# Masks on VectorE in slices, other openings of the sixteen-head layers, and TensorE products that nobody reads

**Profile.** One profiled execution on the slowest core, in us unless ns is written; L12 is line 12 of the kernel. 1 busy time (PEld: TensorE's weight loads), 2 busy tenths in 40 slices (PEclk: granted clock), 3 DMA queues, 4 the chain that ended last, 5 costly groups with the idle time before them and its releaser, 6 DMA issues. The chain is left out here.

```text
span 2118.3 us, 47822 instructions
## 1 busy us (share of the span) xinstructions
PE 1625.2 (77%) x16999; PEld 1035.5 (49%) x17006; DVE 1533.1 (72%) x3583; ACT 1184.3 (56%) x2294; POOL 230.8 (11%) x176
## 2 busy tenths in 40 slices
PE   3575999999999877704799979996339939999555
PEld 2453655555555455302466645664228815665323
DVE  6867777777777754877777758986639966666678
ACT  1345555555555432685577737784229826666376
POOL 4603000000000000000000000000746620000000
PEclk8776999999999975757899959997569969999755
DMA  6139500000000010000100200000112230000000
GB/s 239 59 83 200 89 2 0 0 0 0 0 0 0 13 48 14 1 0 0 53 12 12 86 1 2 3 2 2 50 55 79 76 103 11 11 7 7 1 11 30
DMA packets 75007, 72.06 MB, mean 34 GB/s; under 512 B 8588, under 2 KB 65806, under 8 KB 74327
## 3 DMA queue, kind: packets, MB, share of 16 engines
q1 hardware_dynamic: 70007, 57.39, 11.3%
q0 software_dynamic: 4544, 8.47, 1.2%
q10 hardware_dynamic: 288, 3.93, 0.5%
HBM read 42.04 MB, written 28.64 MB: 33 GB/s over the span
## 5 line engine op out<-in xcount | busy, mean ns | idle before, releaser
L903 PE MATMUL banks<-E_XT,arena 128*128 (+1 forms) x1536 | 376.5, 382 | 10.9 <-ACTq L831 10.9
L841 ACT ACTIVATE E_H<-E_h 128x512 f16<-128x512 f32 x256 | 161.2, 630 | 257.8 <-DVE E_h L875 256.5
L867 DVE SCALAR_TENSOR_TENSOR E_H<-E_h,E_H 128x512 f16<-128x512 f32 x256 | 187.0, 730 | 134.5 <-ACT E_H L841 134.5
L923 PEld LDWEIGHTS banks<-arena,E_H 128*128 128x128 f16 x3072 | 178.8, 98 | 114.5 <-DVE E_H L867 86.2
L923 PE MATMUL banks<-arena,E_H 128*128 128x128 f16 x3072 | 215.3, 220 | 23.1 <-DVE E_H L867 19.7
L903 PEld LDWEIGHTS banks<-E_XT,arena 128*128 128x128 f16 x1536 | 140.6, 98 | 134.4 <-ACTq L831 11.0
L1961 DVE TENSOR_REDUCE X_neg_max<-banks 128x8 f32<-128x960 f32 x128 | 148.0, 1156 | 48.3 <-PE banks L2135 47.9
L875 DVE SCALAR_TENSOR_TENSOR E_h<-banks,E_act_out 128x512 f32<-128x512 f32 x256 | 174.9, 683 | 7.1 <-PE banks L903 7.1
L850 ACT ACTIVATE E_act_out<-banks 128x512 f32<-128x512 f32 x256 | 148.3, 579 | 0.1
L1875 ACT ACTIVATE X_PT<-banks 120x1024 f32<-120x1024 f32 x64 | 65.6, 1024 | 56.8 <-PE banks L2154 56.8
L1057 POOL DMA_INDIRECT results<-wide,E_xt x78 | 80.4, 1031 | 61.7 <-ACT wide L1119 43.2
(11 more groups left out here) (405 smaller groups left out, 3778.5 us busy)
## 6 DMA issues: line engine op xcount, KB each, us to landing
by_expert<-wide SPq DMA_DIRECT2D x1, 16770.0 KB, 92.7
E_xt<-by_expert SPq DMA_DIRECT2D x39, 130.0 KB, 2.2
wide<-results SPq DMA_DIRECT2D x8, 512.0 KB, 4.9
L_ctxT<-in_ctxT SPq DMA_DIRECT2D x16, 240.0 KB, 2.8
X_ctxT<-in_ctxT SPq DMA_DIRECT2D x16, 240.0 KB, 2.6
X<-in_x SPq DMA_DIRECT2D x4, 512.0 KB, 5.3
arena<-in_L_ffn_w_gate SPq DMA_DIRECT2D x8, 256.0 KB, 2.8
arena<-in_L_ffn_w_up SPq DMA_DIRECT2D x8, 256.0 KB, 3.7
```

The costliest lines, as they stand in the source:

```text
L841: nc.scalar.activation(H[:, u % 2, 0, :], h[:, u % 2, :], ACT.Copy, scale=H_UP).then_inc(h_high.sem, 1)
L867: nc.vector.scalar_tensor_tensor(out=H[:, u % 2, 1, :], in0=h[:, u % 2, :], scalar=H_UP, in1=H[:, u % 2, 0, :], op0=ALU.mult, op1=ALU.subtract
L903: last = nc.tensor.matmul(bank[:, :], W[:, e, w_part, at:at + 128], XT[:, x_part, bass.ds(turn.i * TOK, TOK)], start=(k == 0), stop=(k == 2))
L923: last = nc.tensor.matmul(c.bank[6 + e % 2][:, b * D:(b + 1) * D], H[:, u % 2, h_part, b * S:(b + 1) * S], W[:, e % E, w_part, D_COLS + f ...
```

**Starting point.**

- median of three runs: 2125.11 us
- profiled execution, its own time: 2120.37 us
- its span: 2118.3 us
- mean granted TensorE clock: 0.848
- TensorE busy: 1625.2 us (77%)
- VectorE busy: 1533.1 us (72%)
- ScalarE busy: 1184.3 us (56%)
- GpSimd busy: 230.8 us (11%)

**Reference program.**

```python
x = x + L0_xattn(ctx, ctx, layernorm(x))          # one head
x = x + L0_ffn(layernorm(x))                      # eight experts of width 512, all used
scores = einsum(q, k) + log(cell_mask) + log(seq_mask)[:, None, :]   # L1_xattn, one head
x = x + L1_ffn(layernorm(x))                      # quantised
x = x + L2_xattn(layernorm(x), ctx, mask_by_key)  # 16 heads of width 8
x = x + L2_ffn(layernorm(x))                      # 16-head self attention, then the best 2 of 8 experts
x = x + L3_xattn(layernorm(x), ctx, mask_by_pair) # 16 heads of width 8
x = x + L3_ffn(layernorm(x))                      # quantised
```

**Patch.** The masks for the second layer are made on VectorE, a turn's 480 columns at a time at the end of each slot. The sequence mask is prepared as 32 x 120, written to DRAM and read back with a broadcast; the mask additions are made at steps 18 and 26 of each turn of the expert loop. The fill of the table `by_expert` (16,770 KB) is issued at the start of the expert loop and no longer in the part before it. In that loop VectorE makes h before the low half of the unit before. In `many_heads` the context is loaded before the mask, the mask by key is loaded to four partitions instead of 128, the transposed input comes first, GpSimd's clearing of V is replaced by ScalarE's, and `keep_warm` runs products whose result is not read: eight at the opening, and two at each step of the two slots that project nothing.

```diff
 def mask_loads(c, eng):
     eng.dma_start(c.wide[:, 3840:7680], c.ins["cell_mask"]).then_inc(c.wide_in, 16)
-    eng.dma_start(c.wide[:, 7680:11520], c.ins["seq_mask"].partition_broadcast(S)).then_inc(c.wide_in, 16)
+    eng.dma_start(c.seq_mask[:, :], c.ins["seq_mask"].rearrange("o (b k) -> (o b) k", k=KEYS)).then_inc(c.wide_in, 16)
...
+def mask_for_layer1(c, dve, turn):
+    v, part = c.nc.vector, bass.ds(turn * (QUAD * KEYS), QUAD * KEYS)
+    shut, cell = c.wide[:, 0:3840], c.wide[:, 3840:7680]
+    dve.wait_ge(c.wide_in, 32)
+    v.tensor_scalar(shut[:, part], cell[:, part], 0.0, MINUS_INFINITY, ALU.is_le, ALU.mult).then_inc(c.masks_made, 1)
+    wait_apart(dve, c.masks_made, turn * 2 + 1, c.apart)
+    v.tensor_scalar(cell[:, part], cell[:, part], LEAST, None, ALU.max).then_inc(c.masks_made, 1)
...
+def seq_mask_spread(c, sp, added):
+    sp.wait_ge(added, 1)
+    sp.dma_start(c.seq_log, c.seq_mask[:, :]).then_inc(c.seq_in, 16)
+    sp.wait_ge(c.seq_in, 16)
+    sp.dma_start(c.wide[:, 7680:11520], c.seq_log.rearrange("b k -> (b k)").unsqueeze(0).partition_broadcast(S)
+                 ).then_inc(c.seq_in, 16)
...
 # experts, ScalarE before the loop
-                    act.wait_ge(c.masks_made, 5)
+                    act.wait_ge(c.masks_made, 2 * TURNS + 2)
+                    nc.scalar.activation(c.seq_mask[:, :], c.seq_mask[:, :], ACT.Ln).then_inc(c.masks_logged, 1)
                     nc.scalar.activation(c.wide[:, 3840:7680], c.wide[:, 3840:7680], ACT.Ln).then_inc(c.masks_logged, 1)
-                    nc.scalar.activation(c.wide[:, 7680:11520], c.wide[:, 7680:11520], ACT.Ln).then_inc(c.masks_logged, 1)
...
 # experts, VectorE in the loop: the low half of unit t - 1 now stands behind h of unit t
+                        if not second and t in MASK_STEPS and turn.runs(t):
+                            part, which = bass.ds(turn.i * (QUAD * KEYS), QUAD * KEYS), MASK_STEPS.index(t)
+                            shut, more = c.wide[:, 0:3840], c.wide[:, 3840 * (which + 1):3840 * (which + 2)]
...
+                            nc.vector.tensor_tensor(shut[:, part], shut[:, part], more[:, part], ALU.add
+                                                    ).then_inc(mask_added.sem, 1)
...
 # many_heads
-            FIRST_ORDER = [KEYS_, VALUES, X_T, QUERIES, *K, *Q]
+        FIRST_ORDER = [X_T, KEYS_, QUERIES, VALUES, *K, *Q]
...
-                    sp.dma_start(raw_words, c.ins["mask2"].partition_broadcast(S)).then_inc(mask_in, 16)
+                    for j in range(4):
+                        sp.dma_start(raw_words[32 * j:32 * j + 1, :], c.ins["mask2"]).then_inc(mask_in, MASK_IN // 4)
...
-            nc.gpsimd.memset(V[:, :, :, :, :], 0.0).then_inc(v_ready, 1)
-            pool.wait_ge(v_ready, 1)
-            nc.gpsimd.memset(V[:, :, :, :, DH:DH + 1], 1.0).then_inc(v_ready, 1)
...
+            def clear_values(parity):
+                Vp = V[:, parity, :, :, :].rearrange("k b h w -> k (b h) w")
+                zero = lambda width: c.w("ident", NK)[:, 0:1].unsqueeze(2).broadcast_to([NK, QUAD * HEADS, width])
+                nc.scalar.activation(Vp[:, :, DH + 1:], zero(31 - DH), ACT.Copy, scale=0.0).then_inc(v_ready, 1)
+                nc.scalar.activation(Vp[:, :, DH:DH + 1], zero(1), ACT.Copy, scale=0.0, bias=1.0).then_inc(v_ready, 1)
...
+                    if not slot.project:
+                        if t == 0:
+                            pe.wait_ge(*taken(IN_PROJ[-1], TURNS - 1))
+                        keep_warm(c, PROJ, 2)
+            keep_warm(c, PROJ, 8)
...
+def keep_warm(c, bank, count):
+    for k in range(count):
+        c.nc.tensor.matmul(bank[:, :].rearrange("p (k s) -> p k s", k=4), c.ident16[:, :],
+                           c.ident16[:, :].unsqueeze(1).broadcast_to([S, 4, S]), start=True, stop=True)
```

More of the change, by code:

```diff
@@ L120, in __init__ @@
         self.masks_logged = ctx.enter_context(nc.semaphore("masks_logged"))
+        self.seq_mask, self.seq_shut = self.wide[0:B, 11776:11776 + KEYS], self.wide[0:B, 12032:12032 + KEYS]
+        self.seq_in = ctx.enter_context(nc.semaphore("seq_in"))
+        self.seq_log = nc.dram_tensor("seq_log", (B, KEYS), F32).ap()
     def w(self, name, rows=128):
@@ L272, in later_loads, with blank_table @@
                   ).then_inc(c.by_key_in, 16)
+def blank_table(c, eng):
     eng.wait_ge(c.blank_made, 2)
@@ L306, in one_head @@
         log_mask = c.wide[:, 0:B * KEYS]
-        seq_shut = None if masked else sb("seq_shut", [S, B * KEYS])
         shifted, rooted = sem("shifted"), sem("rooted")
@@ L359, in _ @@
                 sp.wait_ge(c.rest_in, 16)
[L361 to L364, removed]
         @block.scalar
@@ L462, in slot @@
                         nc.vector.bn_stats(c.stats6[:, bass.ds(at, 1), :], c.X[:, bass.ds(at, 1), :])
+                    if not masked:
+                        mask_for_layer1(c, dve, last)
             slots(dve, slot, norm)
+            if not masked:
+                seq_mask_for_layer1(c, dve)
         @block.tensor
@@ L549, in _, with seq_mask_for_layer1 @@
             slots(pe, slot)
[L552 to L573, removed]
+LEAST, MINUS_INFINITY = 2.0 ** -63, -1e30
+def mask_for_layer1(c, dve, turn):
[5 more added lines that the diff above has]
+    v.tensor_scalar(cell[:, part], cell[:, part], LEAST, None, ALU.max).then_inc(c.masks_made, 1)
+def seq_mask_for_layer1(c, dve):
+    v = c.nc.vector
+    v.tensor_scalar(c.seq_shut[:, :], c.seq_mask[:, :], 0.0, MINUS_INFINITY, ALU.is_le, ALU.mult).then_inc(c.masks_made, 1)
+    dve.wait_ge(c.masks_made, 2 * TURNS + 1)
+    v.tensor_scalar(c.seq_mask[:, :], c.seq_mask[:, :], LEAST, None, ALU.max).then_inc(c.masks_made, 1)
+def seq_mask_spread(c, sp, added):
[4 more added lines that the diff above has]
+                 ).then_inc(c.seq_in, 16)
 def split_layout(c, second):
@@ L819, in experts @@
         LEFT = 4
+        MASK_STEPS = (18, 26)
         turns = lambda eng, run: linked_turns(eng, run, TURNS, UNITS, LEFT)
@@ L824, in experts, with _ @@
             if not second:
+                seq_added, mask_added = sem("seq_added"), Tally(sem("mask_added"), 2)
                 @block.gpsimd
                 def _(pool):
-                    masks_for_layer1_end(c, pool, sem("masks_end"))
+                    pool.wait_ge(c.masks_logged, 2)
+                    nc.gpsimd.tensor_tensor(c.seq_mask[:, :], c.seq_mask[:, :], c.seq_shut[:, :], ALU.add).then_inc(seq_added, 1)
+                @block.sync
+                def _(sp):
+                    seq_mask_spread(c, sp, seq_added)
+                    blank_table(c, sp)
             @block.scalar
@@ L863, in run @@
                     for t in range(turn.steps):
[L864 to L869, removed]
                         if turn.runs(t) and not second:
@@ L877, in run @@
                                                            op0=ALU.mult, op1=ALU.mult).then_inc(h_made.sem, 1)
+                        u = t - 1
+                        if turn.runs(u):
+                            dve.wait_ge(h_high.sem, turn.at(h_high, u))
+                            nc.vector.scalar_tensor_tensor(out=H[:, u % 2, 1, :], in0=h[:, u % 2, :], scalar=H_UP,
+                                                           in1=H[:, u % 2, 0, :], op0=ALU.mult, op1=ALU.subtract
+                                                           ).then_inc(h_low.sem, 1)
+                        if not second and t in MASK_STEPS and turn.runs(t):
+                            part, which = bass.ds(turn.i * (QUAD * KEYS), QUAD * KEYS), MASK_STEPS.index(t)
+                            shut, more = c.wide[:, 0:3840], c.wide[:, 3840 * (which + 1):3840 * (which + 2)]
+                            if which:
+                                dve.wait_ge(c.seq_in, 32)
+                                wait_apart(dve, mask_added.sem, mask_added.at(turn.i, 0), c.apart)
+                            nc.vector.tensor_tensor(shut[:, part], shut[:, part], more[:, part], ALU.add
+                                                    ).then_inc(mask_added.sem, 1)
                         e = (t - FC - 3) // FC
@@ L1672, in many_heads @@
             raw = c.wide[:, B * D:B * D + words].bitcast(U8 if mask == "pairs" else I32)
+        MASK_IN = 64 if mask == "keys" else 16
         if mask == "keys":
@@ L1771, in many_heads @@
         FIRST = Slot(0, 0, True, False, False)
-        if own:
-            FIRST_ORDER = [X_T, KEYS_, QUERIES, VALUES, *K, *Q]
-        else:
-            FIRST_ORDER = [KEYS_, VALUES, X_T, QUERIES, *K, *Q]
+        FIRST_ORDER = [X_T, KEYS_, QUERIES, VALUES, *K, *Q]
         FIRST_BANK = {X_T: 6, KEYS_: 0, QUERIES: 7, VALUES: 1, K[0]: 2, K[1]: 3, K[2]: 4, K[3]: 5,
@@ L1801, in _, with keys_of @@
         def _(sp):
-            if mask:
-                sp.wait_ge(c.wide_in, 32)
+            def keys_of(i):
+                sp.dma_start(keysT[:, :], c.ins["ctxT"][:, i * (QUAD * KEYS):(i + 1) * (QUAD * KEYS)]).then_inc(ctx_in.sem, 16)
+            if not own:
```

(66 more changed lines are left out.)

**After the run.** New time over old: 0.9638, so faster.

Four runs of the changed kernel had a median of 2047.07 us (2044.55 to 2052.51), four of the kernel before 2124.57 us (2117.86 to 2131.83). The ratio is 0.9638, with a 95% interval of 0.9600 to 0.9676: 3.6% faster, 77.5 us. The profiled execution took 2045.05 us, with a span of 2043.2 us.

The account below looks back on a forecast made before the run. GpSimd's mask arithmetic was taken to set the pace in the first attention; in the expert loop TensorE was 98% busy. Terms of 31 + 13 + 13 + 14 = 71 us off 2125 gave 2054 us, range 2025 to 2088.

Parts of the forecast that it names:

- First attention: First layer's attention: moving GpSimd's mask arithmetic to VectorE slices gives back 39 us, less 7 us and some waiting; net 31 us off.
- Three stalls: First attention: four normalisations (23.71 us), a 128x4 product (7.64) and four more normalisations (10.21) would give back 39 us undisturbed.
- The charge for the slices: First attention: mask slices on VectorE lengthen its slots by about 0.9 us for each of eight turns, 7 us.
- Start of the experts: Start of the experts' loop: GpSimd sharing no longer stretches VectorE's products, a 3.39 us logarithm shrinks to 32 rows; 13 us off.
- Order in the loop: Expert loop: making h first opens a cycle of about 2.0 us; 0.05 us for each of 256 units, 13 us off.
- Sixteen-head layers: Sixteen-head layers: unread products 9 us, loads and no GpSimd memset 9 us, 4 us taken back; 14 us off.
- The openings: Three sixteen-head openings: earlier context, small mask load and no GpSimd memset against VectorE give 9 us more.
- the 4 charged: Sixteen-head layers: ScalarE's clearing and the fillers' own time take back 4 us.
- The products that nobody reads: Sixteen-head layers: they hold the clock up in the last turns and at the next opening, some 9 us in all.
- The other side: Slices and fillers lengthen slots bound by VectorE and TensorE, first layer's stall is waiting for loads: 2140 us; slower 0.02.

**Why the prediction was right.**

**The outcome.** Forecast were 2054 us (2025 to 2088), 71 us off; measured were 2047 us, 77.5 off. The main cause is what was forecast: GpSimd's mask arithmetic had kept VectorE from its own work. In a kernel with the masks' part of the change alone, made on VectorE in slices, the first attention went from 131.0 to 93.0 us and the expert loop became 11.0 us shorter. When GpSimd was given four operations on scratch in the changed kernel, whose result nobody reads, the first attention grew by 18.4 us again, and a product of 128x4 elements took 6.03 us for 0.17. That the total came within 7 us of the forecast is partly luck: the terms below add up to 18 us more than was forecast for them, and a slower clock in the second layer, which nobody forecast, took 11.9 us back.

**How the stall works.** In the trace of before the tiny product at 58.35 us lasted 7.64 us, until the end of the GpSimd operation that ran beside it (57.69 to 65.97 us). The four normalisations stood through the rest of two GpSimd operations, which ended at 44.40 and 57.61 us. So VectorE did not run slower, it stood until GpSimd's operation was over. One kind of operation was let go earlier:

```profile
65.94 9.91 POOL L562 TENSOR_SCALAR wide<-wide 128x3840 f32<-128x3840 f32 x1
67.93 7.12 DVE L425 TENSOR_TENSOR L_Pn<-L_P,L_rcp 128x480 f32<-128x480 f32 x1
```

This product of the probabilities, which reads two tiles in SBUF, ended at 75.05 us, 0.80 us before GpSimd's operation; beside GpSimd's first operation on scratch (26.83 to 33.55 us) it ended at 31.79 us, 1.76 us before it. Why is open. Statistics and nearly all operations that read PSUM were spared (0.99 and 0.65 us beside a busy GpSimd). The Trainium skill, "SBUF — State Buffer", section "SBUF: two separate sides", describes it as one pair of ports shared by VectorE and GpSimd, taken as an exclusive lock for a whole instruction; of VectorE's operations it concerns those in a two-port mode and those with two inputs in SBUF. The trace agrees as to when the tiny product and the normalisations were let go (in which mode they ran it does not show), and the spared operations have at most one input in SBUF; the early end of the product of the probabilities does not fit a lock for the whole instruction.

**First attention: 31 us forecast, 38.0 measured.** The mis-sized term is the stall. Three stalls were added up to 39 us, and a fourth was left out: the 7.12 us above, for 0.66. With it they make 45.7 us. The charge for the slices, 7 us, was right: they take 0.80 us a turn, 6.4 us in eight, and the undisturbed slots grew by about 0.9 us. 45.7 less 6.4 is 39.3, near the 38.0, but that sum is not the whole account. A smaller part was the load: the sequence mask is now 15 KB where it was 1920, TensorE's wait for the second context fell from 5.41 to 1.11 us, and VectorE's copy behind it came 4.6 us earlier (27.11 for 31.73 us). Against that, the stalls did not count in full: the second slot took 28.60 us with 23.0 us of stalls in it, which leaves 5.6 us where 8.5 is usual, as the other engines went on meanwhile. How much of the 38.0 us is the load's was not tried by itself; the scratch work alone brought 18.4 us back, with half the busy time of GpSimd (26.94 us against 54.4).

**Start of the experts: 13 us forecast, 14.1 measured.** The forecast was that GpSimd's two additions no longer hold VectorE there and that a logarithm of 3.39 us shrinks to 32 rows. In the kernel with the masks' part alone 3.1 us went before the first SiLU and 11.0 in the loop. Two low halves had taken 4.48 us (at 191.36 us, ending with the first addition) and 7.40 us for 0.69, together 10.5 us. The later fill of the table was part of this kernel and was not tried by itself.

**Order in the loop: 13 us forecast, 22.3 measured.** The mechanism was named rightly: h, ScalarE's high half and VectorE's low half of the same unit followed each other before the next h could begin. Put back alone, the old order cost 22.3 us (531.3 against 509.0). Order and masks together gave the loop 32.5 us. The size was taken from the wrong row. TensorE's busy share, 98%, leaves about 0.05 us a unit; but a unit took 531.3 / 256 = 2.08 us and takes 509.0 / 256 = 1.99 us. Busy shares of a pipelined engine hide this: windows of 400 us in the loop have TensorE busy 390.0 us with the old order and 394.9 with the new, and 3,458 products against 3,612 (4% more).

**Sixteen-head layers: 14 us forecast, 14.7 measured** (9.7 + 3.6 + 1.4). The openings, from the square root to the first maximum of scores, went from 17.8 to 14.1, 18.7 to 15.4 and 14.5 to 12.5 us: 9.0 us where 9 were forecast. Without the products that nobody reads they took 14.3, 15.8 and 12.5 us, so nearly all of it is due to the loads, the order and GpSimd's missing memset, which were not tried one by one. The first turn, in which ScalarE clears half of V, is 1.1, 0.4 and 0.5 us longer than before, 2.0 us of the 4 charged. The products that nobody reads were forecast to bring 9 us in the last turns and the next opening. The last turn and the end of the third layer's cross attention went from 43.1 to 35.8 us, 7.3 less; without these products it took 47.5 us, in one trace. The next opening gained nothing visible from them (15.4, 17.0 and 14.3 us in three traces with them, 15.8 without). In the other two layers they changed nothing: there the clock had been at or near 1.00 in the last turns of scores.

The opening of the third layer's cross attention before and after, from the timelines (an idle time before the operation stands in brackets):

```profile
1012.41 2.66 DVE L1902 TENSOR_SCALAR small<-small 128x128 f32<-128x128 f32 x1 [0.34 <-DVE rstd L209]
...
1018.13 1.94 PE L2051 MATMUL banks<-X_ctxT,small 128*128 128x480 f32 x2 [11.23 <-DMA X_ctxT<-in_ctxT]
```

```profile
949.28 3.56 PE L2231 MATMUL banks<-ident 128*128 128x512 bf16 x8 [3.98 <-PEq L144]
...
951.83 0.22 DVE L2035 TENSOR_SCALAR small<-small 128x128 f32<-128x128 f32 x1
...
953.12 0.97 PE L2089 MATMUL banks<-X_ctxT,small 128*128 128x480 f32 x2
```

Before, the scaling of a weight took 2.66 us beside GpSimd's memset (now 0.22), and TensorE waited for the context, queued behind a broadcast mask, until 6.68 us after the square root at 1011.45. After, the same products start 3.27 us after it (949.85), and take 0.97 us for two where they took 1.94, since the granted clock is 1.00 there and was 0.50: 3.56 us of products that nobody reads stood in front of them. Without those the two took 1.81 us but started 2.39 us after the square root, 0.88 us earlier, at a clock of 0.50: what the products give by the clock they take by their own time.

**What was not forecast: the second layer's attention, 11.9 us longer.** Its code is unchanged. Two kernels with the same instructions up to its end (the masks' part alone, and the changed kernel with the old order in the loop) took 103.8 and 116.1 us there, at a granted clock of 0.66 and 0.51. Over six traces it took 103.7, 103.8, 112.9, 115.6, 115.6 and 116.1 us. So this term comes and goes with the clock: the same instructions gave both. Both short values had the old order in the expert loop ahead of them, but so had 116.1; the three traces with the new order had 112.9, 115.6 and 115.6. Whether the change makes the long value likelier is open; nothing was tried on it. The Trainium skill, "TensorE: Matmul & The Clock Gate", section "What's actually happening", says that the clock has two levels and that the point of the switch varies from run to run of one kernel. The trace agrees with the first (1.00 and 0.50 in undisturbed windows), and the two kernels with the same instructions, 0.66 against 0.51 on average, fit the second. Without this term the spans differ by 87.0 us (75.1 + 11.9).

**The other side.** 2140 us would have needed the first attention's stall to be a wait for loads. The scratch work on GpSimd, with no load behind it, brought stalls of the same kind back, so loads were the smaller part. The slices did lengthen the slots, by about 0.9 us each, as charged.

**What to carry to other kernels.**

An operation on GpSimd that reads or writes SBUF is not free because GpSimd is idle: in the trace look at what VectorE's small operations beside it take (0.17 us became 7.64), and cut such work into slices on VectorE. In a software pipeline across two engines, let the next item's first step go ahead of the last item's last step; price it by the period from item to item, not by the busy share of the engine that looks full. Products that nobody reads pay only where the clock really falls while work is left, so look at the granted clock in windows first.

**What the hardware showed that was not expected.**

Part of the time is decided by TensorE's clock from one execution to the next. The second layer's attention, with 288 products and long waits between them, took from 103.7 to 116.1 us with unchanged code, and the executions of the kernel before spread from 2113.78 to 2136.88 us, at granted clocks of 0.849 and 0.839. The products that nobody reads are not seen to cost time in the fourth layer's attention (259.4 us with and without them), although they stand in TensorE's queue at 14 steps.
